# Masked adjacency times layer-normalised features: x loaded first, remainder mask on GpSimd, four more sign passes on ScalarE, the end in two pieces

**Profiler page.** One profiled execution on the slowest core, in us unless ns is written; L12 is line 12 of the kernel. 1 busy time (PEld: TensorE's weight loads), 2 busy tenths in 40 slices (PEclk: granted clock), 3 DMA queues, 4 the chain that ended last, 5 costly groups with the idle time before them and its releaser, 6 DMA issues.

```text
span 291.4 us, 10379 instructions
## 1 busy us (share of the span) xinstructions
PE 243.3 (83%) x4737; PEld 235.9 (81%) x4737; DVE 252.3 (87%) x223; ACT 213.4 (73%) x213; POOL 215.1 (74%) x101
## 2 busy tenths in 40 slices
PE   2307669789989999599999898998699999999970
PEld 0007669789979999499999897998599999999970
DVE  0999999999999797997949988999999499999943
ACT  3587269999975678897747767779898377777840
POOL 7029906999999999798978977666797677777600
PEclk9999979799979999979999997999599999999997
DMA  7999999689999999999999999999999999998202
GB/s 201 422 397 420 415 418 394 229 365 306 418 416 413 419 415 417 417 418 416 418 418 417 416 415 415 416 415 418 417 417 422 417 418 418 415 417 368 107 2 118
DMA packets 18060, 109.30 MB, mean 375 GB/s; under 512 B 1392, under 2 KB 1472, under 8 KB 18000
## 3 DMA queue, kind: packets, MB, share of 16 engines
q1 hardware_dynamic: 17216, 105.90, 89.8%
q10 hardware_dynamic: 752, 2.66, 2.3%
q0 software_dynamic: 48, 0.08, 0.1%
HBM read 105.89 MB, written 2.62 MB: 372 GB/s over the span
## 4 chain that ended last, share of the span: by engine, by line
PE 32%; DMA 25%; DVE 16%; POOL 15%; issue 9%; ACT 1%; SPq 0%; POOLq 0%; ACTq 0%; DVEq 0%
DMA a_ring<-adj_t 23%; PE ps L416 13%; PE ps L418 13%; POOL neg L275 13%; DVE m_ring L553 7%; PE ps L438 6%; DVE stats L514 3%; DMA x_sb<-x 2%; POOL h_full L260 1%; DVE out_sb L579 1%; ACT h_full L334 1%; DVE var L518 1%; DVE var L517 1%; DVE ps L538 1%; DVE mean L516 1%
## 5 line engine op out<-in xcount | busy, mean ns | idle before, releaser
L553 DVE SCALAR_TENSOR_TENSOR m_ring<-ps,label_col,a_ring 128x1792 bf16<-128x1792 uint8 (+2 forms) x117 | 222.0, 1946 | 22.2 <-DMA a_ring<-adj_t 19.9
L416 PE MATMUL ps<-h_sb,m_ring 128*128 128x129 f16 x1560 | 199.0, 226 | 26.8 <-POOL h_sb L254 11.7
L358 ACT ACTIVATE junk<-a_ring 128x3584 uint8<-128x3584 uint16 (+5 forms) x60 | 174.5, 2921 | 47.1 <-DMA a_ring<-adj_t 47.0
L418 PE MATMUL ps<-h_sb,m_ring 128*128 128x128 f16 x1560 | 198.9, 227 | 0.0
L275 POOL TENSOR_SCALAR neg<-a_ring 128x3584 bf16<-128x3584 f32 (+2 forms) x57 | 169.1, 2981 | 35.4 <-DMA a_ring<-adj_t 33.0
L416 PEld LDWEIGHTS ps<-h_sb,m_ring 128*128 128x128 bf16 x1560 | 157.8, 102 | 29.8 <-issue 17.9
L418 PEld LDWEIGHTS ps<-h_sb,m_ring 128*128 128x128 bf16 x1560 | 156.1, 100 | 0.0
L438 PE MATMUL ps<-h_sb,neg 128*128 128x1 f16 x1520 | 46.2, 163 | 5.0 <-POOL neg L275 5.0
L438 PEld LDWEIGHTS ps<-h_sb,neg 128*128 128x128 bf16 x1520 | 43.8, 96 | 5.9 <-POOL neg L275 5.7
L252 POOL CAST h_sb<-h_full 128x1280 f16<-128x1280 f32 x4 | 5.5, 1370 | 23.4 <-ACT h_full L334 23.4
L334 ACT ACTIVATE h_full<-x_sb,shift,rstd 128x128 f32<-128x128 f32 x40 | 15.8, 481 | 4.3 <-DVE shift L532 2.2
(11 more groups left out here) (59 smaller groups left out, 59.4 us busy)
## 6 DMA issues: line engine op xcount, KB each, us to landing
a_ring<-adj_t SPq DMA_DIRECT2D x19, 1792.0 KB, 13.8
a_ring<-adj_t SPq DMA_DIRECT2D x19, 1664.0 KB, 16.6
a_ring<-adj_t SPq DMA_DIRECT2D x19, 1544.0 KB, 15.2
x_sb<-x SPq DMA_DIRECT2D x4, 640.0 KB, 15.5
h_full<-h ACTq DMA_DIRECT2D x4, 640.0 KB, 8.8
result<-out_sb SPq DMA_DIRECT2D x2, 832.0 KB, 7.1
a_ring<-adj_t SPq DMA_DIRECT2D x1, 896.0 KB, 11.7
result<-out_sb SPq DMA_DIRECT2D x1, 896.0 KB, 12.9
```

Source lines behind the costliest of these rows:

```text
L358: nc.scalar.activation(junk[k % 2][:, 0:nb * w].rearrange("p (b i) -> p b i", i=w), a_u16[:, q % SLOTS, 0:nb, 0:2 * w:2], ACT.Copy, accum_ ...
L416: nc.tensor.matmul(acc(k, 0, W1), m, h_sb[:, b, 0:W1], start=(b == 0 and k % PER_BANK == 0), stop=False, skip_group_check=True)
L418: mm = nc.tensor.matmul(acc(k, 0, F), m, h_sb[:, b, W1:W], start=False, stop=(b == NB - 1), skip_group_check=True)
L553: nc.vector.scalar_tensor_tensor(m_ring[:, at % MR, 0:WIDTH[g]], label_row[g], label_col[:, b:b + 1], a_ring[:, q % SLOTS, b % 2, 0:WIDTH[ ...
```

**Starting point.**

| | us |
|---|---|
| median of 3 executions | 292.94 (292.7 to 293.95) |
| the profiled execution's own time | 293.23 |
| its span on the core | 291.4 |
| busy: TensorE, weight load, VectorE, ScalarE, GpSimd | 243.3, 235.9, 252.3, 213.4, 215.1 |
| moved from HBM and to it | 109.30 MB, mean 375 GB/s |
| mean granted clock of TensorE | 0.952 |

**Task.**

```python
def reference(x, adj, L0_gnn_h0, L0_gnn_y):        # N = 5000, F = 128, C = 16
    h = maximum(layernorm(x), 0.0)
    A = adj * (y @ y.T)                            # y is one-hot: keeps adj[i, j] where the labels agree
    row_l1 = maximum(sum(abs(A), axis=1, keepdims=True), 1e-12)
    support = (A / row_l1) @ h
    return x + 0.9 * support + 0.1 * h0            # all f32
```

**Modification.**

- The loads of x go out ahead of all others on SyncE's queue; those of y_t and y move to ScalarE's queue. VectorE makes the statistics of all 40 blocks in one go (`find_variance`, `find_affine`, here without the stage argument and over all columns) and copies the labels of all groups before it masks the first block.
- The relu and split of h's part 1 come after chunk 1 instead of chunk 3.
- The small loads that spread the remainder's labels move from ScalarE's queue to SyncE's, behind the loads of the first five chunks. The remainder is masked by GpSimd in two operations instead of VectorE in one.
- In the last group four more chunks (3, 7, 11, 15) have their sign pass on ScalarE, so that chunk 19 makes five; GpSimd and TensorE have no sign work there.
- Groups 0 and 1 are finished by VectorE in one operation per block, where ScalarE scaled the rows and GpSimd added the base.
- The last block of the last group is masked, summed, finished and stored in two pieces, of 6 and 7 row blocks; the one-hot check moves to the end of VectorE's masks, and the final flag's sum behind the last rows.

```diff
...
-    RELU_AT = (-1, 3, 5, 9)
-    STAGES = [slice(0, PART), slice(PART, B)]
+    RELU_AT = (-1, 1, 5, 9)
+
+    PIECES = [(0, 6), (6, GROUP[-1])]
...
-        return c == CHUNKS - 1
+        return c == CHUNKS - 1 or (g == NG - 1 and c % 4 == 3)
...
-            def load_x(n):
+            for n in range(B // PART):
                 bs = slice(n * PART, (n + 1) * PART)
                 sp.dma_start(x_sb[:, bs, :], x[:, bs, :]).then_inc(x_loaded[n], 16)
 
-            sp.dma_start(yt_sb.bitcast(F32), y_t[:, :]).then_inc(yt_loaded, 16)
-            load_x(0)
-            sp.dma_start(y_sb[:, :, :], y[:, :, :]).then_inc(y_loaded, 16)
-
             def store_group(g):
-                if g < NG - 1:
-                    sp.wait_ge(out_ready, g + 1)
-                else:
-                    sp.wait_ge(rows_ready, FIRST[g] + GROUP[g])
+                sp.wait_ge(rows_ready, FIRST[g] + GROUP[g])
                 sp.dma_start(out[:, FIRST[g]:FIRST[g] + GROUP[g], :], out_sb[:, 0:GROUP[g], :]).then_inc(out_stored, 16)
+
+            def store_piece(first, end):
+                b = FIRST[NG - 1]
+                sp.wait_ge(rows_ready, b + end)
+                sp.dma_start(out[:, b + first:b + end, :], out_sb[:, first:end, :]).then_inc(out_stored, 16)
+
+            def spread_remainder_labels():
+                sp.dma_start(rem_adj[:, :], rem[:, :]).then_inc(rem_loaded, 16)
+                sp.wait_ge(labels_narrow, len(label_tiles))
+                sp.dma_start(rem_labels[:, :], label_u8[0:REM, :].rearrange("r (s k) -> r s k", k=RK),
+                             ).then_inc(rem_labels_placed, 16)
+                sp.wait_ge(label_col_ready, 1)
+                sp.dma_start(rem_label_col[:, :],
+                             label_col[0:REM, NB:B].rearrange("r (s k) -> r s k", s=1).to_broadcast([REM, RC // REM, 1]),
+                             ).then_inc(rem_label_placed, 16)
...
+                if q == SLOTS - 1:
+                    spread_remainder_labels()
                 if g > 0 and c == 6:
                     store_group(g - 1)
-            store_group(NG - 1)
-            sp.wait_ge(out_stored, 16 * NG)
+            for first, end in PIECES:
+                store_piece(first, end)
...
-            def place_remainder():
+            def mask_remainder():
+                pool.wait_ge(rem_loaded, 16)
+                pool.wait_ge(rem_label_placed, 16)
+                nc.gpsimd.tensor_scalar(rem_same[:, :], rem_labels[:, :], rem_label_col[:, 0:1], None,
+                                        ALU.is_equal).then_inc(rem_compared, 1)
+                pool.wait_ge(rem_compared, 1)
+                nc.gpsimd.tensor_tensor(rem_m[:, :], rem_same[:, :], rem_adj[:, :], ALU.mult).then_inc(rem_masked, 1)
+                pool.wait_ge(rem_masked, 1)
                 pool.wait_ge(m_rem_cleared, 1)
-                pool.wait_ge(rem_masked, 1)
                 pool.dma_start(m_rem[0:REM, :].rearrange("r (s k) -> r s k", k=RK), rem_m[:, :]).then_inc(rem_placed, 16)
...
-            def add_base(g):
-                nb = GROUP[g]
-                pool.wait_ge(rows_ready, FIRST[g] + nb)
-                pool.wait_ge(base_ready, -(-(FIRST[g] + nb) // PART))
-                nc.gpsimd.tensor_tensor(out_sb[:, 0:nb, :], out_sb[:, 0:nb, :], x_sb[:, FIRST[g]:FIRST[g] + nb, :],
-                                        ALU.add).then_inc(out_ready, 1)
...
+            act.dma_start(yt_sb.bitcast(F32), y_t[:, :]).then_inc(yt_loaded, 16)
+            act.dma_start(y_sb[:, :, :], y[:, :, :]).then_inc(y_loaded, 16)
...
-                act.wait_ge(var_ready, stage + 1)
-                nc.scalar.activation(root[:, bs], var[:, bs], ACT.Sqrt).then_inc(root_ready, 1)
-
-            act.wait_ge(table_ready, 1)
             for k, (g, i, w) in enumerate(label_tiles):
-                if k == tiles_through[0]:
-                    find_root(0)
                 act.wait_ge(labels_spread, k + 1)
...
-            act.wait_ge(labels_narrow, len(label_tiles))
-            act.dma_start(rem_labels[:, :], label_u8[0:REM, :].rearrange("r (s k) -> r s k", k=RK),
-                          ).then_inc(rem_labels_placed, 16)
-            act.wait_ge(label_col_ready, 1)
-            act.dma_start(rem_label_col[:, :],
-                          label_col[0:REM, NB:B].rearrange("r (s k) -> r s k", s=1).to_broadcast([REM, RC // REM, 1]),
-                          ).then_inc(rem_label_placed, 16)
+            act.wait_ge(table_ready, 1)
+            act.wait_ge(var_ready, 1)
+            nc.scalar.activation(root[:, :], var[:, :], ACT.Sqrt).then_inc(root_ready, 1)
...
-            def scale_rows(g):
-                if g > 0:
-                    act.wait_ge(out_stored, 16 * g)
-                act.wait_ge(recip_ready, g + 1)
-                for k in range(GROUP[g]):
-                    nc.scalar.activation(out_sb[:, k, :], acc(k, 0, F), ACT.Copy, scale=recip[:, k:k + 1],
-                                         ).then_inc(rows_ready, 1)
 
...
+            def sum_last_block():
+                for n, (first, end) in enumerate(PIECES):
+                    pe.wait_ge(masked, NG * NB + n)
+                    sum_blocks(NG - 1, NB - 1, first, end).then_inc(sums_closed, 1)
...
+                        if g < NG - 1 and b == NB - 1:
+                            sum_block(g, b).then_inc(sums_closed, 1)
+                        elif b < NB - 1:
+                            sum_block(g, b).then_inc(m_used, 1)
                     if c == (17 if g == 0 else 3):
                         sum_remainder(g)
                     if not sign_on_act(g, c):
                         sum_negatives(g, c)
-                nc.tensor.matmul(ps[:, 0, SIGN_COL:SIGN_COL + 1], m_rem[:, FIRST[g] * P:FIRST[g] * P + P],
-                                 m_rem[:, 0:1], start=False, stop=True, skip_group_check=True).then_inc(sums_closed, 1)
+            sum_last_block()
...
-            def mask_remainder():
-                dve.wait_ge(rem_loaded, 16)
-                dve.wait_ge(rem_labels_placed, 16)
-                dve.wait_ge(rem_label_placed, 16)
-                nc.vector.scalar_tensor_tensor(rem_m[:, :], rem_labels[:, :], rem_label_col[:, 0:1], rem_adj[:, :],
-                                               ALU.is_equal, ALU.mult).then_inc(rem_masked, 1)
+            def mask_columns(g, b, i, w):
+                q, at = place[g, b // 2], g * NB + b
+                nc.vector.scalar_tensor_tensor(m_ring[:, at % MR, i:i + w], label_row[g][:, i:i + w], label_col[:, b:b + 1],
+                                               a_ring[:, q % SLOTS, b % 2, i:i + w], ALU.is_equal,
+                                               ALU.mult).then_inc(masked, 1)
 
             def mask_block(g, b):
-                q = place[g, b // 2]
                 at = g * NB + b
                 if at >= MR:
-                    dve.wait_ge(m_used, at - MR + 1)
-                nc.vector.scalar_tensor_tensor(m_ring[:, at % MR, 0:WIDTH[g]], label_row[g], label_col[:, b:b + 1],
-                                               a_ring[:, q % SLOTS, b % 2, 0:WIDTH[g]], ALU.is_equal,
-                                               ALU.mult).then_inc(masked, 1)
-
-            def finish_sums(g):
-                nb = GROUP[g]
-                dve.wait_ge(sums_closed, g + 1)
-                nc.vector.tensor_copy(bad[:, SIGN_BAD + g:SIGN_BAD + g + 1], ps[:, 0, SIGN_COL:SIGN_COL + 1])
-                whole, over = nb // PER_BANK, nb % PER_BANK
-                totals = ps[:, 0:whole, F:F + (PER_BANK - 1) * W1 + 1:W1]
+                    g0, b0 = divmod(at - MR, NB)
+                    if b0 == NB - 1:
+                        dve.wait_ge(sums_closed, g0 + 1)
+                    else:
+                        dve.wait_ge(m_used, at - MR + 1 - g0)
+                if (g, b) == (NG - 1, NB - 1):
+                    for first, end in PIECES:
+                        mask_columns(g, b, first * P, min(end * P, WIDTH[g]) - first * P)
+                else:
+                    mask_columns(g, b, 0, WIDTH[g])
...
-            find_variance(0)
+            find_variance()
             find_label_col()
-            keep_labels(0)
-            find_affine(0)
+            find_affine()
+            for g in range(NG):
+                keep_labels(g)
...
-                    if (g, c) == (0, 0):
-                        for later in range(1, NG):
-                            keep_labels(later)
-                    if (g, c) == (0, 1):
-                        find_variance(1)
-                    if (g, c) == (0, 2):
-                        find_affine(1)
-                    if (g, c) == (0, 4):
-                        check_one_hot()
-                    if (g, c) == (0, 5):
-                        mask_remainder()
                     if g > 0 and c == 0:
-                        finish_sums(g - 1)
-            finish_sums(NG - 1)
+                        finish_sums(g - 1, 0, GROUP[g - 1])
```

(121 more changed lines are left out.)

**Outcome.** Change in run time: +0.63%.

The changed kernel takes 294.52 us (median of 9, 294.29 to 295.99), the kernel before 293.01 us (median of 9); the ratio is 1.0063, 95% interval 1.0047 to 1.0079: slower by 0.6%, 1.5 us. The profiled execution took 295.99 us, the slowest of the nine, with a span of 294.2 us against 291.4: the two traces lie 2.8 us apart where the medians lie 1.5 us apart.

A forecast was written before the change was run, and what follows sets the result against it. Bounds in turn: DMA time lost in the opening, full transfers with TensorE unbroken in group 2, then last rows and store. Opening 0, group 2 2.5 us, end 1.5 us: 292.9 - 4 = 288.9 us, range 285.0 to 293.0.

The forecast's parts named there:

- the labels' landing "near 32 us": Opening: labels queued behind five chunks and x, about 12.5 MB at 418 GB/s; GpSimd's first sign pass about 9 us later.
- 0, give or take 2 us: Opening's term: the hole in the transfers moves from 50 to 35 us more than it shrinks, so no net gain.
- the pause of 10 us: Opening: GpSimd idles 10.16 us for part 1's relu before the change; predicted no longer needed after its later start.
- again near 115 us: After the opening: despite starting about 9 us later, GpSimd's backlog was to end at this time as before.
- The way to slower: Labels at 36 us or later, ring empty 8 us, VectorE's rows holding slots, 1.5 us back: 296 us; slower given 0.11.
- 4 us: Whole predicted gain: 2.5 us from group 2's sign passes and 1.5 us from the end, with 0 for the opening.
- the four sign passes: Group 2: four passes over neg leave TensorE, 0.63 us each, for a gain of 2.5 us.
- The end in two pieces: Kernel's end: hides the first rows and about half the store, for a gain of 1.5 us.
- fit, barely: Group 2: VectorE takes 3.4 us of rows with 6.4 us room; ScalarE four passes of about 2.8 us with 14.
- the rival cause: Opening, from the experiments: x first and statistics in one go, delaying the first relu, cause the loss; no chance given.

**Why the prediction was wrong.**

**The cause.** The change put one small load, 39 KB that spread the remainder's labels, behind the loads of five chunks, and GpSimd may not begin its sign passes before it has landed, since neg lies over the labels' buffer. With the load sent ahead of chunks 2 to 4 and of the remainder's own 156 KB on the same queue and nothing else changed, the kernel took 286.15 us where the changed kernel took 294.52; on ScalarE's queue, 286.27 us. So this one place costs 8.3 us, and the rest of the change is worth 6.5 to 7 us (292.76 to 286.27 us and 293.24 to 286.15 us, ratios 0.9775 and 0.9762, in two comparisons of their own). Taken by the ratios to the kernel before (1.0063 for the changed kernel), the place costs 8.4 to 8.8 us.

**The step that failed: the labels' landing "near 32 us", and with it the opening's "0, give or take 2 us".** The prediction saw the wait. It had the load land near 32 us, so that GpSimd's first sign pass would start 9 us late, near 32.4 us; it set the pause of 10 us that would no longer be needed against this, and put 0 into the sum. Measured, the first pass started at 37.86 us, 14.4 us late, and the opening lost 5.1 us of transfer instead of 0.

- Why the load came late. The prediction added up 12.5 MB at 418 GB/s, some 30 us, and allowed about 2 us on top. But the first 8 us moved only 155 GB/s, which is 5.0 us lost, and GpSimd was released 2 to 3 us after the large loads had run dry (351 GB/s at 34 to 35 us, 10 at 36 to 37). Why the small loads behind them took these 2 to 3 us was not taken apart.
- Setting the pause against the late start was right. 14.4 us late less a pause of 10.16 us is 4.3 us. GpSimd's fifth sign pass, for which the load of the tenth chunk waits, started 4.2 us later than in the kernel before (54.2 against 50.06 us), and the transfers up to about 80 us lacked 15.8 us in place of 10.7. With the labels' load on ScalarE's queue the first pass was 5.9 us late (29.32 us), the fifth 4.3 us early (45.8 us), and the transfers lacked 7.2 us. An estimate between these two kernels: with a first pass at 32.4 us the transfers would lack some 10.3 us, next to 10.7 before, and the time would be near 289.4 us. So the 0 would have been about right if the load had landed when the prediction had it.
- The pause as a cushion. In the kernel before, GpSimd waited 10.16 us for the relu of part 1; there the same late labels alone cost 2.7 us (295.42 against 292.76 us), because the pause took up 9.6 of 12.7 us. The change had spent this pause already, so in the changed kernel each microsecond by which the labels came later than thought counted in full: 8.5 us of GpSimd's start between the two places of the load, 8.3 us of time.
- The end of GpSimd's backlog, "again near 115 us", was a poor measure. Its last pass over group 0 ended at 115.4 us before and at 121.7 in the changed kernel; with the remainder masked by VectorE again it ended at 118.6, and the time stayed the same (294.99 us). The prediction left GpSimd's two operations for the mask out of the backlog, 67.52 to 71.42 us in the trace; by that run they cost nothing that can be measured.

The balance in the medians: 5.1 us more lacking in the opening, 3.3 to 3.7 us gained at the end, 1.5 us slower. It fits to within some tenths, but the trace of the changed kernel is that of its slowest execution, 2.8 us longer than the one before and not 1.5, so part of the 5.1 us may belong to that execution.

**The way to slower was named, with the right mechanism.** It had the labels at 36 us or later, an empty ring for 8 us, TensorE at half clock, and 296 us; measured were 37.9 us, some 7 us with next to no transfers, a granted clock of 0.50 from 38 to 46 us, and 294.5 us. It was given 0.11. Two of its parts did not come: VectorE's added rows cost the later groups nothing that their throughput shows (417 and 416 GB/s, against 416 and 418 before), and the end gave back more than 1.5 us.

**The end and the last group, "4 us": right in sum.** With the opening (first loads, statistics, labels, mask of the remainder) left as before and everything behind it changed, the kernel gained 3.7 us (289.08 us). Within it the four sign passes were put at 2.5 us and gave 1.4 us alone (291.41 us, 0.8 to 2.0). The end in two pieces was put at 1.5 us; in the traces the time from VectorE's first look at the sums to the end went from 9.3 to 8.1 us. The rest shows at the last masks: TensorE's sums came 4.1 us behind them before, 2.2 us with the sign passes moved, and 1.3 us with everything behind the opening changed. Which part of the change gave this last 0.9 us was not tried. In the changed kernel 3.3 us of the gain are there, from the last masks' start to the end: its one-hot check stands between the last masks and the sums, and VectorE gets to the sums 7.2 us after the masks' start against 6.8 us in the kernel that makes the check in group 0. This can't outweigh 5.1 us.

**VectorE and ScalarE "fit, barely": right.** VectorE went to 61.71 and ScalarE to 56.43 of 65 us between 200 and 265 us with transfers at 416 GB/s.

**The opening without the labels' wait: a gain.** The first relu came 5.6 us later (21.15 against 15.58 us), which looked like the rival cause. But the changed kernel with the labels' load back on ScalarE's queue is 2.8 us faster than the kernel with only the later parts of the change. No pause for part 1 is left in it. How the 2.8 us divide between x first, the statistics in one go, the earlier relu of part 1 and the mask on GpSimd was not tried.

The Trainium skill, DMA: Bandwidth & Descriptors, section "Issuing engines are not separate DMA queues", says that starting DMAs on several engines saves only the sequencer's issue time, usually little. Here moving one load from SyncE's to ScalarE's queue saved 8.3 us, so that sentence alone would mislead. The page's section "Queues, rings and completion order" has it that descriptors are consumed in the order of their ring and that the DMA engines take turns between the queues' rings. The runs agree with this: the load on SyncE's queue cost nothing once less stood ahead of it.

**What to carry to other kernels.**

- When a small load moves to another queue, add up the bytes ahead of it and ask who waits for it; if that is an engine which frees the ring's slots, the wait comes back as a hole in the transfers. Place such loads by their consumer's deadline.
- Price a delay by the time in which the transfers have nothing to do, not by when an engine's backlog ends. An idle stretch of an engine is a cushion: it may be set against a delay, but once it is spent, an error in the delay's size goes into the time in full. So the range has to follow from how surely the delay itself is known.

**What the runs showed of the hardware.**

- VectorE's small operations on f32 statistics became 15 times longer beside GpSimd's sign passes. In the kernel before (timeline of VectorE; GpSimd's passes end at 36.04 us):

```profile
29.86 3.08 DVE L517 TENSOR_TENSOR var<-mean 128x30 f32<-128x30 f32 x1
32.97 3.12 DVE L518 SCALAR_TENSOR_TENSOR var<-var,stats 128x30 f32<-128x30 f32 x1
36.13 0.21 DVE L520 TENSOR_TENSOR var<-var,stats 128x30 f32<-128x30 f32 x1
```

  In the changed kernel the same operation on 40 columns, with GpSimd idle, took 0.20 us (VectorE's timeline):

```profile
16.73 0.20 DVE L509 TENSOR_TENSOR var<-mean 128x40 f32<-128x40 f32 x1
```

  And with the same 30 columns, in the kernel before with the labels' load moved to SyncE's queue, where GpSimd stood idle at that time:

```profile
28.55 0.19 DVE L518 TENSOR_TENSOR var<-mean 128x30 f32<-128x30 f32 x1
28.77 0.21 DVE L519 SCALAR_TENSOR_TENSOR var<-var,stats 128x30 f32<-128x30 f32 x1
```

  The length of the slow ones is that of one of GpSimd's passes (3.15 us), and each ends with a pass (at 3.15 us each, GpSimd's four end near 26.6, 29.7, 32.9 and 36.04 us). The Trainium skill, GPSIMD Engine Reference, section "Specifications", has it that GpSimd's SBUF interfaces are shared with VectorE, with contention for VectorE's instructions with two SBUF inputs; these two have two, and the traces agree. The delay came back to GpSimd: the relu of part 1, for which it then paused 10.16 us, began at 42.18 us in the kernel before and at 35.07 us in the run where GpSimd stood idle. Statistics before the first sign pass escape it; what that is worth in the changed kernel was not measured.
- x issued first did not come first. In the kernel before, x's part 0 was issued at 1.21 us and VectorE began on it at 7.02 us; in the changed kernel it was issued at 0.75 us and VectorE began at 8.37 us, and the first 8 us moved 155 GB/s in place of 221. Why is open; it was not tried.
- TensorE's granted clock stood at 0.50 (1.2 of 2.4 GHz) from 38 to 46 us of the changed kernel, and at 0.61 from 37 to 38 us; TensorE had no work from 35 to 41 us. It was back at 1.00 by 48 to 50 us, with TensorE at work since 41 us.
